# Five layers of edge passes over a graph: where the row of numbers for the masks lies

**Profile.** One profiled execution on the slowest core, in us unless ns is written; L12 is line 12 of the kernel. 1 busy time (PEld: TensorE's weight loads), 2 busy tenths in 40 slices (PEclk: granted clock), 3 DMA queues, 4 the chain that ended last, 5 costly groups with the idle time before them and its releaser, 6 DMA issues. The chain is left out here.

```text
span 19066.2 us, 200079 instructions
## 1 busy us (share of the span) xinstructions
PE 9664.8 (51%) x45592; PEld 8536.2 (45%) x45593; DVE 8062.4 (42%) x19346; ACT 2089.0 (11%) x4374; POOL 13310.0 (70%) x12625
## 2 busy tenths in 40 slices
PE   0571104777768233332777775777772333333333
PEld 0230104777743133332677775777762333333333
DVE  6997704555540133334555554333333222222222
ACT  0450000111136100000111111111110000000000
POOL 0578876777767777775577775666666777677775
PEclk9785555555569555555555555555555555555555
DMA  1570001111149211112111113111122111211111
GB/s 44 189 263 2 2 2 16 24 24 24 24 130 303 67 24 24 24 24 39 27 26 26 26 26 25 24 24 24 24 22 30 27 27 27 31 28 27 27 27 27
DMA packets 788971, 856.81 MB, mean 45 GB/s; under 512 B 330764, under 2 KB 618188, under 8 KB 788669
## 3 DMA queue, kind: packets, MB, share of 16 engines
q0 software_dynamic: 393440, 370.17, 13.6%
q1 hardware_dynamic: 395482, 486.09, 7.8%
HBM read 395.97 MB, written 457.57 MB: 45 GB/s over the span
## 5 line engine op out<-in xcount | busy, mean ns | idle before, releaser
L235 POOL DMA_INDIRECT typed_rows<-typed_table,typed_index x3520 | 3707.4, 1053 | 1199.5 <-issue 1119.6
L235 POOL DMA_INDIRECT prop_rows<-node_table,prop_index x3520 | 3395.7, 965 | 1297.4 <-issue 1109.9
L321 PE MATMUL prop_sums<-prop_rows,prop_mask 128*128 128x64 f32 x7040 | 1615.0, 424 | 3066.3 <-DMA prop_rows<-node_table,prop_index 3035.8
L321 PEld LDWEIGHTS prop_sums<-prop_rows,prop_mask 128*128 128x128 f32 x7040 | 1534.7, 330 | 3146.6 <-issue 3146.6
L321 PE MATMUL typed_sums<-typed_msg,typed_mask 128*128 128x64 f32 x7040 | 1609.0, 423 | 2373.8 <-DVE typed_msg L377 1861.1
L321 PEld LDWEIGHTS typed_sums<-typed_msg,typed_mask 128*128 128x128 f32 x7040 | 1528.8, 329 | 2500.9 <-issue 2500.9
L1164 POOL DMA_INDIRECT order_b<-move_b_what,move_b_at x1700 | 2048.3, 1205 | 672.7 <-issue 517.4
L235 POOL DMA_INDIRECT attention_rows<-node_table,attention_index x1760 | 1769.1, 1005 | 923.6 <-issue 445.5
L235 POOL DMA_INDIRECT cosine_rows<-node_table,cosine_index x1760 | 1777.6, 1010 | 839.2 <-issue 516.6
L347 DVE TENSOR_TENSOR prop_mask<-rec_a,iota 128x1024 f32<-128x1024 f32 x440 | 539.1, 1226 | 2812.9 <-PE prop_sums L321 2812.9
L321 PE MATMUL attention_sums<-attention_msg,attention_mask 128*128 128x65 f32 x3520 | 807.5, 421 | 643.1 <-DVE attention_msg L418 631.8
(11 more groups left out here) (276 smaller groups left out, 14562.0 us busy)
## 6 DMA issues: line engine op xcount, KB each, us to landing
typed_table<-y_buf SPq DMA_DIRECT2D x442, 448.0 KB, 3.0
typed_table<-spare SPq DMA_DIRECT2D x440, 448.0 KB
typed_rows<-typed_table,typed_index POOLq DMA_INDIRECT x3520, 2.5
prop_rows<-node_table,prop_index POOLq DMA_INDIRECT x3520, 2.5
cosine_rows<-node_table,cosine_index POOLq DMA_INDIRECT x1760
attention_rows<-node_table,attention_index POOLq DMA_INDIRECT x1760, 2.5
order_b<-move_b_what,move_b_at POOLq DMA_INDIRECT x1700, 2.5
node_table<-tab SPq DMA_DIRECT2D x8, 1666.0 KB, 19.0
```

Of the source, the lines that this page charges most:

```text
L235: pool.indirect_dma_start(rows[s.slot][:, j, :], None, table, bass.IndirectOffsetOnAxis(ap=index[s.slot][:, j:j + 1], axis=0),).then_inc(g ...
L321: mm = pe.matmul(sum_ap(s.slot, j), mask[s.slot][:, j, :], what, start=(j % per == 0), stop=(j % per == per - 1), skip_group_check=True)
```

**Starting point.**

| | before |
|---|---|
| median of 3 executions | 19059.1 us (19055.72 to 19335.49) |
| span of the profiled execution | 19066.2 us |
| GpSimd (POOL) busy | 13310.0 us, 70% |
| TensorE (PE) busy | 9664.8 us, 51% |
| VectorE (DVE) busy | 8062.4 us, 42% |
| ScalarE (ACT) busy | 2089.0 us, 11% |
| mean granted TensorE clock | 0.549 of full speed |

**Computes.**

```python
# typed layer, twice: mean over the incoming edges of each type, then one matrix per type
seg = dst * r + edge_type
agg = segment_sum(h[src], seg).reshape(n, r, d)
cnt = segment_sum(ones(E), seg).reshape(n, r, 1)
h = relu(einsum('nrd,rdk->nk', agg / maximum(cnt, 1.0), W_r) + h @ W_root + b) + relu(h @ res_W + res_b)
# cosine layer: Wh = h @ W + b; weights from the cosine similarity of both ends of an edge
prop = segment_sum((base * sim)[:, None] * Wh[col], row)       # for positive and for negative sim
# attention layer
edge_e = exp(leaky_relu(s_src[src] + s_dst[dst]))
h_prime = segment_sum(edge_e[:, None] * h[dst], src) / segment_sum(edge_e, src)[:, None]
# propagation, twice
h1 = segment_sum(norm[:, None] * x[row], col)
```

**Patch.** In all edge passes but attention, `numbers` is a PSUM tile of 128 x 128 float32, into which ScalarE copies `c["iota"]` once at the start of the pass. The comparisons that make masks and type masks read their second operand from it. VectorE waits once for the copy. In the attention pass the operand is `c["iota"]` as before.

```diff
@@ -194,6 +194,9 @@
         if typed:
             kinds = [sb(f"kinds{s}", [P, G, R], mdt) for s in range(2)]
 
+        numbers = c["iota"][:, :] if kind == "attention" else ps("numbers", [P, 512])[:, 0:P]
+        numbered = sem("numbered")
+
         cleared = sem("cleared")
         masked = sem("masked")
         gathered = [sem(f"gathered{s}") for s in range(2)]
@@ -244,6 +247,8 @@
 
             @block.scalar
             def _(act):
+                if kind != "attention":
+                    nc.scalar.copy(numbers, c["iota"][:, :]).then_inc(numbered, 1)
                 if beside is not None:
                     beside["act"](act)
 
@@ -342,10 +347,10 @@
                     if typed:
                         t = field(3, s.g).unsqueeze(2).broadcast_to([P, G, R])
                         dve.tensor_tensor(kinds[s.slot][:, :, :], t,
-                                          c["iota"][:, 0:R].unsqueeze(1).broadcast_to([P, G, R]), ALU.is_equal)
+                                          numbers[:, 0:R].unsqueeze(1).broadcast_to([P, G, R]), ALU.is_equal)
                     loc = field(f_local, s.g).unsqueeze(2).broadcast_to([P, G, P])
                     dve.tensor_tensor(mask[s.slot][:, :, :], loc,
-                                      c["iota"][:, :].unsqueeze(1).broadcast_to([P, G, P]),
+                                      numbers.unsqueeze(1).broadcast_to([P, G, P]),
                                       ALU.is_equal).then_inc(masked, 1)
 
                 def chain(s, n):
@@ -439,6 +444,8 @@
 
                 dve.memset(acc[:, :], 0.0).then_inc(cleared, 1)
                 dve.wait_ge(cleared, 1)
+                if kind != "attention":
+                    dve.wait_ge(numbered, 1)
                 make_masks(Step(0, 0, 0))
                 over_steps(dve, NG, step)
                 add_sums(Step(NG - 1, 1, NG // 2 - 1))
```

**Estimate beforehand.** The prediction took GpSimd's gather issue, 10.0 us a step, to bound the kernel where the change acts. Gains of 290 (typed) + 50 (propagations) + 30 (cosine) + 40 (scatters) = 410 us gave 18,640 us, range 18,540 to 18,800.

**After the run.** New time over old: 0.9769, so faster.

| | before | after |
|---|---|---|
| median | 19057.4 us | 18607.6 us |
| range of the runs | 19053.98 to 19335.49 | 18597.95 to 18611.24 |
| ratio, with its 95% interval | | 0.9769 (0.9756 to 0.9782) |
| span of the profiled execution | 19066.2 us | 18609.4 us |
| GpSimd busy | 13310.0 us | 12768.7 us |

What follows compares the result with a forecast made beforehand.

Steps and rivals of the forecast that it cites:

- What bounds the kernel: Where the change acts: GpSimd's issue of eight gathers a step, 10.0 us a step, with VectorE idle about half.
- How a gather is held: Second typed pass: a gather issue meeting the mask comparison takes 1.99 us instead of 0.95 and ends as the comparison does.
- The typed passes: Typed gathers lose 363 us to stalls; with 70 us left to message products, a gain of 290 us.
- The propagations: Gathers of the two last passes lose 3520 x 0.015 = 53 us; a gain of 50 us.
- The term left to the message products: Typed passes: stalls by message products, with two SBUF operands, remain; 70 us of the typed share.
- The cosine pass: Gathers lose 106 us, half to message products; 30 us come back, steps being partly bound by the VectorE-TensorE chain.
- The scatters beside the count pass: Scatters lose 1700 x 0.025 = 42 us, 1205 ns against 1180 for one meeting nothing; a gain of 40 us.
- The way to no gain: Typed and cosine passes: 10.0 us steps shift message products onto gather issues, giving back 300 us; time 18,950 us.
- The sum: Whole kernel: gains of 290 + 50 + 30 + 40 = 410 us, for a time of 18,640 us.

**Why the prediction was right, and where a size was off.**

**The cause.** The kernel became 450 us faster because GpSimd is no longer held up while VectorE compares. With the same copy and waits but the row in a second SBUF tile, it took 19055.5 us, the time of before (19056.8); with the operands changed over, so that the other one lay in PSUM in three of the passes, it took 18613.0 us, the time of after (18607.6). What decides is that one of the two inputs of the VectorE instruction isn't in SBUF, whichever. This is also what the Trainium skill says, in SBUF — State Buffer, section Who interferes with whom: a VectorE instruction with two SBUF inputs contends with a GpSimd instruction that reads SBUF, because its second input comes through the read interface that both share, and with at most one SBUF input, outside the 2-port perf modes (faster modes that some VectorE instructions have), it doesn't. The traces agree, with 1.99 us for a held gather and 0.94 us for one under a mask that reads PSUM. That it is the list of indices which GpSimd reads from SBUF at that moment was not tried.

**What bounds the kernel.** The prediction said that GpSimd's issuing does, at 10.0 us a step, with VectorE half idle. That held in the typed passes, the propagations and beside the count pass: there GpSimd's lost time came back in full. It did not hold in the cosine pass. In the second typed pass, 190 of the 1760 gathers took over 1.1 us before and 1 after, and the pass lost 182 us.

**How a gather is held.** The prediction read that a held gather ends as the comparison does. It ends 0.82 us later: in the timeline of before the mask ended at 8007.52 us and the gather at 8008.34. Most of the 0.94 us that a gather takes comes after the comparison. The sum went by mean durations, so this changed no term.

**The typed passes, 290 us predicted: 322 measured (140 + 182). The propagations, 50 predicted: 76 measured.** The prediction took the means of all gathers against a rounded 0.95 us, and so had 363 us of stalls in the typed passes (3520 x 0.10, as it is written, gives 352) and 53 in the propagations. Counted gather by gather in the traces, what the gathers over 0.96 us lost fell from 377 us to 63 in the typed passes and from 66 to nothing in the propagations, which makes 314 and 66. The other 8 us of each group are no stalls: a gather that nothing holds took 946 ns in the trace of before and 944 in that of after. It also took 944 in the kernel with the row in a second SBUF tile, which is no faster than before, so this is hardly the change's doing. The term left to the message products was good: 70 us predicted, 63 left, and 63 us more gained when the weights of the products lay in PSUM too.

**The cosine pass, 30 us predicted: 11 measured.** This step failed. The prediction gave half of 106 us of stalls to the message products and called the pass partly bound by the chain of VectorE and TensorE. (If the 30 us are what that chain takes away, its own figures leave 23.) In the trace of before the products made only 29 of 113 us of stalls, and the change took away all but 14 us; but hardly any of the 99 us came back in time, because that chain bounds nearly every step of the pass. GpSimd now waited for the messages, to free a buffer, 203.1 us instead of 105.0, which is 98 us more; this line is of before (us in total, times, longest):

```profile
POOL cosine_rows L235 <- DVE cosine_msg L404: 105.0, 155, 3.4
```

and this of after:

```profile
POOL cosine_rows L238 <- DVE cosine_msg L409: 203.1, 176, 3.7
```

One turn of the chain, in the timeline after: message, sums, look-up, product, a row of small operations, message again, 11.01 us, and none of these waits for a gather.

```profile
9701.08 0.69 DVE L409 TENSOR_TENSOR cosine_msg<-cosine_rows,cosine_small 128x512 f32<-128x512 f32 x1
9701.90 3.67 PE L326 MATMUL cosine_sums<-cosine_msg,cosine_mask 128*128 128x64 f32 x16 [2.05 <-DVE cosine_msg L409]
...
9705.37 3.62 PE L306 MATMUL cosine_found<-tab,cosine_mask_t 128*128 x16
...
9709.12 0.70 DVE L391 TENSOR_TENSOR cosine_prod<-cosine_found,cosine_rows 128x520 f32<-128x520 f32 x1 [2.13 <-PE cosine_found L306]
...
9712.09 0.69 DVE L409 TENSOR_TENSOR cosine_msg<-cosine_rows,cosine_small 128x512 f32<-128x512 f32 x1
```

The trace of before already had the sign of it: VectorE's cosine product waited for TensorE in 215 of 220 steps, 443.9 us in all, and for gathers in 5, 27.4 us. With the last stalls of these gathers removed too (943 ns each), the masks of the pass still spanned 2373.6 us, against 2375.6. Where the 11 us came from stays open.

**The scatters beside the count pass, 40 us predicted: 37 measured.** With only the type masks reading SBUF again, 31 of them were lost: it is the shorter type masks (0.70 us), and not the masks over 128 nodes, that hold the scatters, 111 of 1700 for 35 us in the trace of before.

**The way to no gain.** The prediction feared that at a faster pace the message products would fall on the issues, for 300 us. They hardly moved: by the ends of the held gathers, products held 182 gathers of the typed and cosine passes before and 165 after, and what is left are 63 us in the first typed pass and 14 us in the cosine pass.

**The sum.** 410 us predicted against 450; the forecast was 18,640 us, and the time of 18,607.6 us lies in the range of 18,540 to 18,800. Two terms that were too small outweighed the one that was too large, so a part of the closeness is luck.

**What to carry to other kernels.**

Where GpSimd sends indirect DMAs and bounds the kernel, look for those that take longer than their median and for what VectorE runs in their first tenths of a microsecond: a `tensor_tensor` that began earlier and has two SBUF inputs delayed them here until it ended. Keeping a constant operand in PSUM removed the delay at no cost to VectorE (1.22 us a mask before and after), where PSUM has room for it, and it may be either operand. Ask which instruction does it pass by pass: beside the count pass it was the shorter type mask. Count only stalls in stages whose chain is GpSimd's own: in the cosine pass 99 us of stalls were worth 11.

**What the runs showed of the hardware.**

- A held issue ends a fixed time after the instruction that holds it. All 190 held gathers of the second typed pass before ended 0.81 to 0.82 us after the end of a mask or product, and the 111 held scatters beside the count pass 1.05 to 1.07 us after a type mask. Unheld, they take 0.94 and 1.18 us, so both stopped about 0.12 us into the issue (an estimate from these differences).
- The order of starts decides who waits, and the border is sharp. In the second typed pass before, with the issue 0.01 to 0.04 us behind the mask, the gather took 0.94 to 0.95 us and the mask 1.26 to 1.30 instead of 1.22; with 0.05 to 0.18 us the mask took 1.22 to 1.23 us and the gather 1.87 to 2.00. The two losses are not alike: at most 0.08 us for VectorE, and up to 1.05 us for GpSimd.
- The Trainium skill, in the same section of SBUF — State Buffer, tells of a probe in which a `tensor_copy` stalled DMAs sent by GpSimd and a `tensor_tensor` didn't, and infers that generating descriptors needs the write interface, which `tensor_tensor` leaves alone. For indirect DMAs the traces of this case differ: 1.99 us against 0.95 under a `tensor_tensor` with two SBUF inputs.
